# A third staging buffer for the background weight reduction, and another split of its steps over the stages

**Profile.** How to read it: one execution, slowest core, us unless ns; L and a number is a source line. 1 busy time by engine, 2 the same in 40 slices (tenths; PEclk the granted TensorE clock), 3 DMA queues, 4 the chain that set the end, 5 groups by cost and what they waited for, 6 DMA issues and landing times.

```text
span 6885.3 us, 39972 instructions; the slowest of 8 cores (6839.4 to 6885.3 us)
## 1 busy us (share of the span) xinstructions
PE 3116.5 (45%) x11500; PEld 1155.2 (17%) x11500; DVE 2459.0 (36%) x3167; ACT 982.1 (14%) x2137; POOL 290.5 (4%) x494
## 2 busy tenths in 40 slices
PE   0113333522222222222225998577777742246566
PEld 0000000200000000000001343233333311122222
DVE  2655553133333333333332001344434421134444
ACT  5101110122122121121223100000000012200000
POOL 0010001000000000000000000100000000000000
PEclk9995555555555555555557999798898865567778
DMA  6550001311111111111115444533433411122222
GB/s 197 180 173 12 19 12 39 98 44 43 67 43 43 61 43 45 65 43 59 45 43 139 110 103 112 178 125 144 159 122 132 150 68 67 68 99 96 112 113 99
DMA packets 113552, 614.73 MB, mean 89 GB/s; under 512 B 17764, under 2 KB 19868, under 8 KB 51260
## 3 DMA queue, kind: packets, MB, share of 16 engines
q0 software_dynamic: 61552, 382.47, 17.6%
q1 hardware_dynamic: 33356, 196.13, 8.0%
q10 hardware_dynamic: 18432, 33.56, 1.3%
HBM read 617.32 MB, written 50.33 MB: 97 GB/s over the span
## 4 chain that ended last, share of the span: by engine, by line
PE 44%; DVE 24%; ACT 11%; DMA 10%; issue 9%; DVEq 1%; POOL 1%; ACTq 0%; SPq 0%; POOLq 0%
PE pb L1249 12%; PE pb L1447 7%; PE pb L1087 6%; DVE ppcol L413 3%; DMA pp<-wgu 2%; ACT exsb L980 2%; ACT usb L977 2%; PE pb L988 2%; PE pbt L1372 2%; DMA wdf<-wd 2%; PE pb L991 2%; PE pb L1056 2%; DVE rrow_sb L661 2%; DVE exsb L983 2%; DMA xt<-x_tm 2%
## 5 line engine op out<-in xcount | busy, mean ns | idle before, releaser
L1249 PE MATMUL pb<-wgut,k1r 128*128 128x512 bf16 x4096 | 925.3, 389 | 306.0 <-DVE wgut L1234 285.9
L413 DVE TENSOR_REDUCE ppcol<-pp 128x1 f32<-128x2048 f32 x192 | 435.4, 2281 | 879.4 <-DMA pp<-wd 651.5
L1447 PE MATMUL pb<-k2a,wdt 128*128 128x512 bf16 x1024 | 418.7, 409 | 316.6 <-DVE wdt L1437 316.6
L1249 PEld LDWEIGHTS pb<-wgut,k1r 128*128 128x128 bf16 x4096 | 407.0, 100 | 823.9 <-issue 368.5
L927 PE MATMUL pbt<-identb,pn 128*128 128x128 bf16 x128 | 34.0, 266 | 926.8 <-DVE pn L921 926.8
L1087 PE MATMUL pb<-it,wosb 128*128 128x512 bf16 x2048 | 444.5, 380 | 15.5 <-DMA wosb<-wo 15.5
L1447 PE MATMUL pb<-k2b,wdt 128*128 128x512 bf16 x1024 | 417.8, 408 | 0.0
L983 DVE TENSOR_TENSOR exsb<-exsb,msw_s 128x512 bf16<-128x512 bf16 x256 | 108.8, 425 | 858.6 <-ACT exsb L980 858.6
L988 PE MATMUL pb<-exsb,onesb 128*1 128x512 bf16 x256 | 149.5, 584 | 547.6 <-DVE exsb L983 547.6
L1272 DVE SCALAR_TENSOR_TENSOR hst<-pb,r1col,ast 128x512 f32<-128x512 f32 x128 | 96.1, 751 | 624.5 <-PE pb L1249 591.3
L1372 PE MATMUL pbt<-identb,k2tm 128*128 128x128 bf16 x512 | 135.2, 264 | 347.1 <-ACT k2a L1376 120.9
(11 more groups left out here) (233 smaller groups left out, 3815.9 us busy)
## 6 DMA issues: line engine op xcount, KB each, us to landing
pp<-wgu POOLq DMA_DIRECT2D x128, 1024.0 KB, 6.7
pp<-wd POOLq DMA_DIRECT2D x64, 1024.0 KB, 5.2
wguf<-wgu SPq DMA_DIRECT2D x64, 1024.0 KB, 7.7
wguf<-wgu POOLq DMA_DIRECT2D x64, 1024.0 KB, 8.0
wdf<-wd SPq DMA_DIRECT2D x43, 1024.0 KB, 8.8
wosb<-wo POOLq DMA_DIRECT2D x16, 2048.0 KB, 13.3
h_spill<-hst ACTq DMA_DIRECT2D x128, 256.0 KB, 2.1
xt<-x_tm SPq DMA_DIRECT2D x28, 1024.0 KB, 6.9
```

The source lines that it names most:

```text
L413: bg.append(("vector", lambda e, b=bi, cix=idx: e.reduce_sum(ppcol[:, cix:cix + 1], pp_buf[b][:], axis=AX.X, apply_absolute_value=True).th ...
L1249: st=(cc == 0), sp=(cc == NCH - 1): e.matmul(bkk.ps[:, 0:512], k1r[c][:, 128 * tt:128 * (tt + 1)], wgu_t[p][:, 512 * c:512 * (c + 1)], sta ...
L1447: e.matmul(bkth[th].ps[:, 0:512], wd_t[fb][:, 128 * fl:128 * (fl + 1)], s[:], start=st, stop=sp))
```

**Old kernel.**

| | before |
|---|---|
| time, median of 2 runs | 6878.31 us (6875.3 to 6881.31) |
| the profiled execution's own time | 6886.9 us |
| its span, slowest core | 6885.3 us |
| TensorE, matmuls busy | 3116.5 us (45%) |
| VectorE busy | 2459.0 us (36%) |
| ScalarE busy | 982.1 us (14%) |
| GpSimd busy | 290.5 us (4%) |
| L413, the background reductions | 192, 2281 ns each, 435.4 us busy, 879.4 us idle before them |
| loads of the background blocks | 192 of 1 MB, 6.7 us (wgu) and 5.2 us (wd) from issue to landing |
| mean DMA rate over the span | 89 GB/s |
| stages on the slowest core | attention ends at 3631 us; Wg stage to 3820 us; Wo stage to 4279 us; last reductions to 4322 us |

**Reference program.**

```python
xn = _layernorm(x)
# attention: 16 heads of 128
q = rmsnorm(rope((xn @ Wq_c @ Wq_up)))            # low-rank q
k_sw, v_sw = rmsnorm(rope(xn @ Wk)), xn @ Wv      # one shared k/v head
ck = rmsnorm(xn.reshape(b, nb, 16 * 2048) @ W_comp)
c_out  = softmax_with_sink(q @ ck.T * scale, valid) @ ck
sw_out = softmax_with_sink(50 * tanh(q @ k_sw.T * scale / 50), window_512) @ v_sw
ao = (c_out + sw_out)                             # 4 groups of 512 columns
inter = einsum('btgf,gfi->btgi', ao, Wg)          # 512 -> 2048 in each group
att = inter.reshape(b, t, 8192) @ Wo
# ffn
def _quant_weight(w):
    scale = clip(mean(abs(w)), EPS, None)         # over the whole matrix
    return clip(round(w / scale), -1, 1) * scale
h = _quant_act(xn) @ _quant_weight(w_gate_up).T
a, g = split(h, 2)
ffn = _quant_act(silu(a) * g) @ _quant_weight(w_down).T
return x + att + ffn
```

**Change tried.** The background work gets a third staging buffer, and each load waits for the reduction three blocks back, not two. The drains are set anew: 10 entries in place of 14 in each of the 32 turns of attention, 4 in place of 1 in each of the 64 steps of the Wg stage, 6 in place of 2 in each of the 16 steps of the Wo stage.

```diff
     ppes = es.enter_context(ExitStack())
-    s_ppv = [mksem("s_pp0"), mksem("s_pp1")]
-    pp_buf = [_sb(ppes, nc, f"pp{i}", [128, 2048], F32, side="right") for i in range(2)]
+    s_ppv = [mksem("s_pp0"), mksem("s_pp1"), mksem("s_pp2")]
+    pp_buf = [_sb(ppes, nc, f"pp{i}", [128, 2048], F32, side="right") for i in range(3)]
     pp_specs = [("wgu", k) for k in range(128)] + [("wd", k) for k in range(64)]
-    pp_cnt = [0, 0]
+    pp_cnt = [0, 0, 0]
     for idx, (wname, k) in enumerate(pp_specs):
-        bi = idx % 2
-        if idx >= 2:
-            bg.append(("gpsimd", lambda e, n=(idx - 1): e.wait_ge(s_pf.h, n),
+        bi = idx % 3
+        if idx >= 3:
+            bg.append(("gpsimd", lambda e, n=(idx - 2): e.wait_ge(s_pf.h, n),
                        None))
...
@@ attention, at the end of each (head, half)
             aoc_free[cpar] = tok_ao
-            drain_bg(14)
+            drain_bg(10)
@@ Wg stage, after each oc
-            drain_bg(1)
+            drain_bg(4)
@@ Wo stage, after each cc
-        drain_bg(2)
+        drain_bg(6)
```

**After the run.** Run time went down by 0.97%.

| | before | after |
|---|---|---|
| time, median | 6883.2 us (15 runs) | 6821.65 us (16 runs) |
| ratio to before | | 0.9903, 95% interval 0.987 to 0.9935 |
| the profiled execution's own time, its span | 6886.9 us, 6885.3 us | 6852.11 us, 6850.5 us |

The kernel became 1.0% faster: 62 us between the medians, 67 us by the ratio, where the forecast's sum had 153 us (6878 to 6725).

What follows compares the result with a forecast made beforehand. The prediction took no engine to be full in attention, whose serial heads' turns each end with VectorE's weight reductions. Its terms summed as 6878 - 182 - 43 + 72 = 6725 us, range 6670 to 6800 us.

Steps and rivals of the forecast that it cites:

- attention: Between attention's 32 turns: 2.5 reductions a turn, all loaded ahead, take 5.7 us in place of 11.4 us, saving 182 us.
- the gap before the FFN: Before the FFN, TensorE idle: nine left-over reductions taking 43 us, all but one block done earlier, saving 43 us.
- the Wg stage: Wg stage: 64 blocks of 1 MB, 16 a turn at 3.3 us each, make a turn 65 us, costing 72 us more.
- The way to end slower: Wg stage: 64 blocks don't overlap, about 8 us each; stage grows 374 us, kernel about 7030 us; slower given 0.03.

**Why the prediction was right in its terms and wrong in its sum.**

The main cause of the small gain: the change was forecast to save 153 us and saved 62 us between the medians (67 us by the ratio), because it made the normalization stage about 105 us longer (202.7 to 307.1 us on core 4, 109 us on the mean of cores 4 to 7), and the forecast had that stage at no change. The stage is 16 turns; in each VectorE normalizes 128 channels of x, GpSimd stores a quantized copy ("the spill"), and a drain of 4 background entries follows that the diff leaves alone. The third buffer gives the list of background steps one more block of three entries, so every later piece of the list begins one entry further on in its block. In each of 15 normalization turns VectorE's wait for a 1 MB block then stands in the same turn as the issue of its load. GpSimd issues that load behind the spill, which waits for VectorE's last result of the turn, and so VectorE idles 7.2 us a turn: 107.9 us in 15 waits on core 1, booked to L573, the first instruction of the next turn, which doesn't touch the block. With the cut moved back by one entry in this stage and nothing else changed, the three-buffer kernel took 6719.0 us (ratio to before 0.9757), and the stage 201.0 us. With the cut moved on by one entry in the two-buffer kernel, the whole took 6994.4 us (ratio 1.0153) and the stage 306.0 us. So the cut costs about 100 us in either kernel, and the buffer's presence costs this stage nothing.

Step by step:

- **The step that failed: the sum had three terms, attention, the gap before the FFN and the Wg stage, and none for the stages whose drains the diff leaves alone.** The number of buffers also sets how many entries the first blocks have, and with it the place of every entry behind them. Counting modulo four at the drain of the normalization turns would have shown it: 50 entries beyond the three-entry blocks before, 47 after. With the cut put back in that stage the kernel took 6719.0 us, close to the forecast of 6725 us. That it came within 6 us is partly luck: on the mean of cores 4 to 7 this kernel's attention saved 38 us more than forecast and its Wo stage and gap 4 us more, and its Wg stage cost 30 us more.
- **Attention, forecast 182 us saved: 222 us on core 4, 219.5 us on the mean.** The forecast was that without the fourth reduction, and with three buffers, no turn waits for a block. The mechanism held: no wait is left, and 2.5 reductions a turn stand where 3.5 stood. The time between the turns is 5.37 us (forecast 5.7 us). Before it was 12.17 us, not the forecast's 11.4 us, which came from a single turn at 12.6 us. That turn was among the shortest: turns with four reductions averaged 14.0 us (12.5 to 15.3 us). It reduces blocks of `w_down`, whose loads took 5.0 us from issue to landing in attention (median), against 5.8 us for `w_gate_up`, which most turns reduce. 6.8 us x 32 = 218 us.
- **Which part brought it:** the third buffer alone shortened attention by 90 us and the smaller drain alone by 148 us; together 222 us.
- **The gap before the FFN, forecast 43 us saved: 55.5 us with the Wo stage on core 4, 47.8 us on the mean.** The forecast was that the nine reductions left over there would be done earlier. They are: between the last Wo matmul and the first of the FFN's scale (L1142) TensorE stood 46.3 us before and doesn't stand now (core 4). Core 4's other 8 us lie in the start of gate-up, which took 39 to 47 us on the eight cores before and 39 to 46 us after, so they aren't put down to the change.
- **The Wg stage, forecast 72 us more: 84 us on core 4, 86 us on the mean.** The forecast was that the 64 blocks would set its length, at 3.3 us each and 65 us a turn. They do set it, and a turn takes 67.8 us (271.0 / 4). The 64 blocks and the Wg loads keep the DMA engines 94% busy. The Trainium skill, HBM Reference, section Specifications (TRN2), gives about 358 GB/s for each core when both cores of a pair stream. This trace shows 281 GB/s over the stage on core 1, below that figure, and 347 GB/s in the busiest of 40 slices of it; but single slices of other cores lie above it (398 GB/s on core 4, at the start of the stage). So the runs don't show that this share is what bounds the stage.
- **The way to end slower,** blocks that don't overlap at all and add 374 us to the Wg stage, didn't come: even with two buffers and the new drains the stage grew by only 149 us.

The Trainium skill, Trainium Kernel Development and Optimization, section Best Practices, advises to double-buffer so that DMA and compute overlap. The runs agree only with a condition: with three buffers and the wait placed in the turn of the issue, almost nothing overlapped in the normalization stage (7.2 us of idle time a turn, 307.1 us), and with two buffers and the wait one turn later VectorE waited for no block there (202.7 us).

**What to carry to other kernels.**

Where background work is interleaved by a count of steps, a change of the step list moves every later cut. Check in every stage whose issuing engine is itself held until the end of the turn that the wait for a block stands at least one turn behind the issue of its load. Draining whole blocks doesn't give that: a whole block holds the issue and the wait in one piece, so by the order of the entries the same loss would follow (no run tried it). Buffers give room to load ahead, but the place of the issue on its in-order queue decides whether that happens. And when an engine idles ahead of an instruction for data that the instruction doesn't use, look for a bare wait that stands before it: the group of the real consumer looks better for it. Here the idle time booked to the reductions fell from 879.4 to 298.5 us, while 107.9 us of waits for their blocks were booked to L573.

**What the runs showed of the hardware.**

- With two staging buffers, loads of 1 MB filled 72% of the DMA engines' time (225 GB/s) in the Wg stage, with three 94% (279 GB/s), on core 4, all eight cores running; I hadn't expected so much from the third.
- In the Wg stage after, the block whose load was issued right behind four Wg loads of 0.5 MB took 17.4 to 18.2 us until its landing in each of the four turns on core 1, as did the two loads issued behind it (18.1 to 23.0 us), where the other blocks took 5.5 to 9.5 us. That the Wg loads ahead delay them is the plain reading; no run took the Wg loads away.
- The Wg stage of one and the same instruction order took 268.3 to 272.5 us on the eight cores of one kernel and 279.7 to 287.5 us in the other, whose only difference lies in an earlier stage. These are two executions and the cause is open; a difference of 5% in a stage with the DMA engines this busy isn't by itself a sign of a change in the kernel.
